# Window attention with convolutions: scores and attention on 64x64 quarters of TensorE in place of block-diagonal copies

## The edit

Scores: a matmul over 128 partitions and 98 columns against the block-diagonal kd becomes two matmuls over 64 partitions and 49 columns against k itself, each on one quarter (64 rows by 64 columns) of the array; four in a row take the four quarters. Attention: the same, with the transposed P itself in place of PT. Each has 96 matmuls and weight loads for a row instead of 48. The two row halves of the array write to two different PSUM banks, so the two halves of the softmax are now the two heads, and both are signalled at the end of the scores. The copies kd and PT, their DMAs and the clears of their zeros are gone. TensorE's order of a row becomes: v, the first half of q and k, the transposes of P of the row before, the second half of q and k, the attention of the row before, the scores. The first row of an image other than the first has v later, and the last row of all images but the last has no v. ScalarE, VectorE and GpSimd follow the new order, the normalised row xf gets a second buffer, the setup of the batch norm uses tensor_tensor with constants in SBUF instead of tensor_scalar, the scaling of attn_w goes to ScalarE, and GpSimd's clear of the taps moves behind the batch norm in pieces.

The core of the diff; the matching new orders of ScalarE and VectorE are left out:

```diff
@@ -57,6 +57,8 @@
     NP = len(PASSES)
+    QUARTERS = ((0, 0), (1, 1), (0, 1), (1, 0))
+    UNITS = KC * PAIRS
     TAP_GROUPS = -(-T // WB)
...
@@ -234,7 +229,7 @@
-        Pw = Pn[:, :, :, :, 0:T].rearrange("p (b r) o e k -> p b (r o e) k", b=2)
+        Pw = Pn[:, :, :, :, 0:T].rearrange("p r o e k -> p e (r o) k")
         S = ps[:, SB:SB + 2, 0:ROW].rearrange("p b (g k) -> p b g k", k=T)
...
@@ -324,41 +319,18 @@
-            def spread_k(i, r):
-                sp.wait_ge(qk_lo, i * R4 + 4 * r + KC)
-                for e in range(2):
-                    p = slice(DH * e, DH * (e + 1))
-                    sp.dma_start(kd_rows[p, :, :, e], k[p]).then_inc(k_spread, 16)
-            def spread_p(i, r):
-                if i == 0 and r == 0:
-                    sp.wait_ge(pads_zero, 6)
-                sp.wait_ge(pt_lo, i * R2 + 2 * (r + 1))
-                for e in range(2):
-                    p = slice(DH * e, DH * (e + 1))
-                    sp.dma_start(PT_rows[p, :, e], pt[p]).then_inc(p_spread, 16)
-            spread_k(0, 0)
             for kc in range(KC):
                 sp.dma_start(rows_of(xb[:, 0, kc], 4, N1), rows_of(x_v[0][:, kc], 4, N1)).then_inc(x_loaded, 16)
-            half = PIECES // 2
             for i in range(B):
-                for r in range(1, N1 + 1):
-                    if r < N1 or i + 1 < B:
-                        spread_k(i, r)
-                    spread_p(i, r - 1)
-                    if i and r <= 2:
-                        if r == 1:
-                            sp.wait_ge(res_done, (i + 1) * R2)
-                        store(i - 1, range((r - 1) * half, r * half))
-                    if i + 1 < B and r in (3, 4):
-                        if r == 3:
-                            sp.wait_ge(stored, i * PIECES * 16)
-                        load(i + 1, range((r - 3) * half, (r - 2) * half))
+                if i:
+                    sp.wait_ge(res_done, (i + 1) * R2)
+                    store(i - 1, range(PIECES))
+                if i + 1 < B:
+                    if i:
+                        sp.wait_ge(stored, i * PIECES * 16)
+                    else:
+                        sp.wait_ge(x_loaded, 16 * KC)
+                    load(i + 1, range(PIECES))
...
@@ -392,14 +363,19 @@
             m.then_inc(shift_drawn, 1)
-            nc.gpsimd.memset(taps_f32[:, DVE_CLEARS + ACT_CLEARS:], 0.0).then_inc(taps_zero, 1)
+            pool.wait_ge(bn_ready, 1)
+            for lo in range(DVE_CLEARS + ACT_CLEARS, TAP_WORDS, CLEAR):
+                m = nc.gpsimd.memset(taps_f32[:, lo:min(lo + CLEAR, TAP_WORDS)], 0.0)
+            m.then_inc(taps_zero, 1)
             def split_xn(i, r):
                 if r >= 2:
                     pool.wait_ge(v_done, i * R2 + 2 * (r - 1))
+                    pool.wait_ge(qk_done, i * R4 + 4 * (r - 1))
                 pool.wait_ge(xf_ready, KC * (i * R1 + r + 1))
-                whole = xf[:].rearrange("p k (j t) -> p k j t", t=T)
+                whole = xf[:, r % 2].rearrange("p k (j t) -> p k j t", t=T)
                 high, low = (xn[:, u, r % 2, :, :, 0:T] for u in range(2))
...
@@ -501,27 +477,27 @@
-            def scores_start(i, r):
-                pe.wait_ge(qk_lo, i * R4 + 4 * (r + 1))
-                pe.wait_ge(k_spread, (i * R1 + r + 1) * 2 * 16)
             def scores(i, r, g):
-                p, ob, w = g // 4, g // 2 % 2, g % 2
-                t = (2 * p + w) * T
-                b, s = p // 2, (p % 2 * KC + ob) * T2
-                if r and g % N2 == 0:
-                    pe.wait_ge(s_read, i * R2 + 2 * (r - 1) + b + 1)
+                ob, p = divmod(g, PAIRS)
+                pe.wait_ge(qk_lo, i * R4 + 4 * r + 2 * (ob + 1))
+                if r and g == 0:
+                    pe.wait_ge(s_read, i * R2 + 2 * r)
+                s = (p * KC + ob) * T
                 for n, (u, v) in enumerate(PASSES):
-                    m = nc.tensor.matmul(tokens(ps[DH * w:DH * (w + 1), SB + b, s:s + T2]), q[:, u, ob, t:t + DH],
-                                         kd[:, v, ob, :, 2 * p + w], start=(n == 0), stop=(n == NP - 1))
-                if g % N2 == N2 - 1:
-                    m.then_inc(s_done, 1)
+                    for e, w in QUARTERS:
+                        t = (2 * p + w) * T
+                        m = nc.tensor.matmul(ps[DH * w:DH * (w + 1), SB + e, s:s + T],
+                                             q[DH * e:DH * (e + 1), u, ob, t:t + DH],
+                                             k[DH * e:DH * (e + 1), v, ob, t:t + T],
+                                             start=(n == 0), stop=(n == NP - 1))
+                        if g == UNITS - 1 and n == NP - 1 and (e, w) in QUARTERS[2:]:
+                            m.then_inc(s_done, 1)
             def all_scores(i, r):
-                scores_start(i, r)
-                for g in range(2 * N2):
+                for g in range(UNITS):
                     scores(i, r, g)
...
@@ -543,17 +519,17 @@
-                pe.wait_ge(p_spread, (i * R1 + r + 1) * 2 * 16)
-                if i == 0:
-                    pe.wait_ge(taps_hi, TAPS_BY_ROW[min(r + 2, N1)])
-                    pe.wait_ge(taps_lo, TAPS_BY_ROW[min(r + 2, N1)])
+                pe.wait_ge(pt_lo, i * R2 + 2 * (r + 1))
+                pe.wait_ge(v_lo, i * R2 + 2 * (r + 1))
                 for j in range(N2):
                     for n, (u, v) in enumerate(PASSES):
-                        for ob in range(KC):
-                            to = ps[DH * ob:DH * (ob + 1), OB + j // WB, j % WB * T2:(j % WB + 1) * T2]
-                            m = nc.tensor.matmul(tokens(to), v_head(u, r * N2 + j, ob),
-                                                 PT[:, v, :, j // 2, ob, j % 2], start=(n == 0), stop=(n == NP - 1))
+                        for e, ob in QUARTERS:
+                            rows = slice(DH * e, DH * (e + 1))
+                            at = (j // 2 % 2 * KC + ob) * T2 + j % 2 * T
+                            m = nc.tensor.matmul(ps[DH * ob:DH * (ob + 1), OB + e, j * T:(j + 1) * T],
+                                                 v_head(u, r * N2 + j, ob)[rows],
+                                                 pt[rows, v, j // WB, at:at + T],
+                                                 start=(n == 0), stop=(n == NP - 1))
                 m.then_inc(pv_done, 1)
...
@@ -645,45 +621,38 @@
                     taps_here = TAPS_IN_ROW[r] if i == 0 and r < N1 else ()
-                    early = v_early(i, r)
-                    if r >= 2 and not early:
-                        attend(i, r - 2)
+                    if r < N1 and v_leads(i, r):
+                        project_v(i, r, 0)
+                        for g in taps_here[0:1]:
+                            build_taps(r, g)
+                        project_v(i, r, 1)
+                        for g in taps_here[1:]:
+                            build_taps(r, g)
                     if r < N1 or ahead:
                         project_qk(i, r, (0, 1))
-                    if r >= 2 and early:
-                        attend(i, r - 2)
-                    for e in early:
-                        project_v(i, r, e)
+                    else:
+                        convolve(i, range(CONV_BEFORE))
                     transpose_p(i, r - 1)
-                    if r < N1 and not early:
-                        project_v(i, r, 0)
                     if r < N1 or ahead:
                         project_qk(i, r, (2, 3))
-                    for g in taps_here[0:1]:
-                        build_taps(r, g)
+                    if r < N1 and not v_leads(i, r):
+                        for b in range(2):
+                            project_v(i, r, b)
+                    attend(i, r - 1)
                     if r < N1:
-                        if 1 not in early:
-                            project_v(i, r, 1)
-                        for g in taps_here[1:]:
-                            build_taps(r, g)
                         all_scores(i, r)
-                before = CONV_BEFORE if ahead else CONV_BEFORE + 1
-                convolve(i, range(before))
-                attend(i, N1 - 1)
-                convolve(i, range(before, CSTEPS))
+                convolve(i, range(0 if ahead else CONV_BEFORE, CSTEPS))
                 if ahead:
                     project_v(i, N1, 0)
                 transpose_conv(i, 0)
                 if ahead:
                     project_v(i, N1, 1)
                 transpose_conv(i, 1)
-                if ahead:
-                    scores_start(i, N1)
                 for r in range(N1):
                     if r + 2 < N1:
                         transpose_conv(i, r + 2)
                     if ahead:
-                        for g in range(*(SCORES_BY_ROW + (2 * N2,) * N1)[r:r + 2]):
+                        for g in range(*(SCORES_BY_ROW + (UNITS,) * N1)[r:r + 2]):
                             scores(i, N1, g)
...
@@ -780,10 +749,12 @@
```

(134 more changed lines are left out.)

## The program it belongs to

```python
# x: (32, 256, 56, 56) f32; windows of 7x7 = 49 pixels, 4 heads of 64 channels
xn = (x - bn_mean) * (bn_gamma / sqrt(bn_var + EPS)) + bn_beta
xw = windows(xn)                                  # 64 windows of 256 x 49 for each image
qk = einsum('oc,bchw->bohw', w_qk, xw)            # 512 outputs: q, k
v  = einsum('oc,bchw->bohw', w_v, xw)
attn  = softmax(einsum('bnqd,bnkd->bnqk', q, k) / 8)
x_spa = einsum('bnqk,bnkd->bnqd', attn, v)
# depthwise convolutions 3x3, 5x5, 7x7 of v inside each window
xc = x_spa * attn_w + c3 * c3_w + c5 * c5_w + c7 * c7_w + v
out = x + einsum('oc,bchw->bohw', w_proj, unwindow(xc))
```

## Baseline

| | before |
|---|---|
| median of 3 runs | 582.37 us (581.35 to 586.53) |
| profiled execution, its own time | 581.84 us |
| profiled execution, span of the slowest core (7) | 579.9 us |
| spans of the cores | 576.7 to 579.9 us |
| PE busy | 513.6 us (89%), 9557 matmuls |
| PEld (weight loads) busy | 394.3 us (68%), 9557 loads |
| DVE, ACT, POOL busy | 404.5 us (70%), 337.8 us (58%), 209.2 us (36%) |
| matmuls of the attention (L555), idle before them | 9.5 us, of which 6.9 us put down to the DMA PT<-pt |
| PT<-pt and kd<-k | 64 DMAs of 196 KB each, 3.7 and 3.4 us from issue to landing |

### Profiler output for the unedited kernel

The page is one execution under the profiler, slowest core; times in us unless marked ns, Lnnn a source line. Parts: engine busy times, 40 slices in busy tenths (PEclk is TensorE's granted clock), DMA queues, the critical chain, the costliest instruction groups (busy, mean ns, idle before and its releaser), DMA issues.

```text
span 579.8 us, 21190 instructions; the slowest of 8 cores (576.7 to 579.9 us)
## 1 busy us (share of the span) xinstructions
PE 513.6 (89%) x9557; PEld 394.3 (68%) x9557; DVE 404.5 (70%) x731; ACT 337.8 (58%) x593; POOL 209.2 (36%) x195
## 2 busy tenths in 40 slices
PE   0888888887998989998998999999998999998895
PEld 0566666665975767676975677677875767776862
DVE  8777666664589657765489666766489766764595
ACT  1768888885543666765443666765352666753431
POOL 9333333333055333543055333453054333431031
PEclk9989999999999999999999999999999999999998
DMA  7352465222000777433000577434000572223007
GB/s 182 64 141 58 95 165 134 58 58 58 5 1 1 208 209 192 121 94 78 3 1 1 177 219 199 136 70 100 4 3 0 172 209 71 58 65 80 2 1 222
DMA packets 44041, 53.88 MB, mean 93 GB/s; under 512 B 5680, under 2 KB 37424, under 8 KB 43952
## 3 DMA queue, kind: packets, MB, share of 16 engines
q1 hardware_dynamic: 43952, 52.53, 34.0%
HBM read 13.99 MB, written 12.85 MB: 46 GB/s over the span
## 4 chain that ended last, share of the span: by engine, by line
PE 48%; DVE 27%; ACT 9%; DMA 6%; POOL 4%; issue 3%; SPq 3%; POOLq 0%; DVEq 0%; ACTq 0%
PE ps L481 14%; PE ps L499 11%; DMA PT<-pt 6%; PE ps L579 6%; DVE xb L962 6%; PE ps L620 5%; PE ps L540 4%; POOL Pn L413 4%; PE ps L517 3%; DVE Pn L914 3%; DVE mx L912 3%; ACT xf L713 3%; DVE O L947 3%; PE ps L555 3%; PE ps L598 2%
## 5 line engine op out<-in xcount | busy, mean ns | idle before, releaser
L481 PE MATMUL ps<-xn,wqk 128*128 128x392 f16 x768 | 143.5, 335 | 0.6 <-DVE k L871 0.3
L413 POOL TENSOR_TENSOR Pn<-Pn,rs 128x392 f32<-128x392 f32 x64 | 55.3, 866 | 228.0 <-DVE rs L923 228.0
L481 PEld LDWEIGHTS ps<-xn,wqk 128*128 128x128 f16 x768 | 70.2, 97 | 54.4 <-issue 3.5
L499 PE MATMUL ps<-wv,xn 128*64 128x128 f16 x3072 | 98.0, 220 | 2.2 <-issue 2.2
L499 PEld LDWEIGHTS ps<-wv,xn 128*64 128x64 f16 x3072 | 88.0, 110 | 14.8 <-issue 13.7
L421 POOL TENSOR_TENSOR xc<-O,xc 128x392 f16<-128x392 f32 x47 | 43.2, 933 | 118.2 <-ACT xc L767 118.2
L620 PE MATMUL ps<-xc,wp 128*128 128x392 f16 x384 | 70.2, 333 | 5.8 <-DVE xb L962 5.5
L713 ACT ACTIVATE xf<-xb,bna 128x392 f32<-128x392 f32 x64 | 69.4, 1093 | 9.0 <-DVE bna L867 8.8
L733 ACT ACTIVATE vc<-ps 128x512 f16<-128x512 f32 x64 | 38.3, 599 | 52.1 <-PE ps L499 43.7
L555 PE MATMUL ps<-PT,vc 128*64 128x98 f16 x1536 | 53.1, 224 | 9.5 <-DMA PT<-pt 6.9
L555 PEld LDWEIGHTS ps<-PT,vc 128*64 128x64 f16 x1536 | 49.7, 154 | 13.4 <-DMA PT<-pt 8.1
(11 more groups left out here) (73 smaller groups left out, 712.9 us busy)
## 6 DMA issues: line engine op xcount, KB each, us to landing
kd<-k SPq DMA_DIRECT2D x64, 196.0 KB, 3.4
PT<-pt SPq DMA_DIRECT2D x64, 196.0 KB, 3.7
xb<-in_x SPq DMA_DIRECT2D x24, 392.0 KB, 6.6
out_x<-xb SPq DMA_DIRECT2D x24, 392.0 KB, 4.9
out_x<-xb SPq DMA_DIRECT2D x2, 980.0 KB, 5.9
xb<-in_x SPq DMA_DIRECT2D x2, 784.0 KB, 8.3
xb<-in_x SPq DMA_DIRECT2D x2, 588.0 KB, 7.3
out_x<-xb SPq DMA_DIRECT2D x2, 588.0 KB, 4.5
```

Of the source, the lines that this page charges most:

```text
L413: nc.gpsimd.tensor_tensor(Pw[:, b], Pw[:, b], rs[:, b].unsqueeze(2).broadcast_to([P, N2, T]), ALU.mult).then_inc(p_ready, 1)
L481: m = nc.tensor.matmul(tokens(ps[:, QKB + g % 2, 0:ROW]), wqk[:, u, kc, h * P:(h + 1) * P], xn[:, v, r % 2, kc, :, 0:T], start=(n == 0 and ...
L499: m = nc.tensor.matmul(ps[DH * e:DH * (e + 1), VB + b, j % WB * CP:(j % WB + 1) * CP], xn[:, u, r % 2, kc, j], wv[:, v, kc, e], start=(n = ...
```

## Expected

The prediction took TensorE to set the pace inside an image. Scores and attention -11 us, setup -7, waits for PT -6.9 and image ends +7.5 sum to about -17 us: 565 us, range 540 to 605.

## Measured

The edit cost 12.7% of the run time.

The changed kernel takes 658.07 us (median of three runs, 652.65 to 660.68) where the kernel before takes 582.02 us: 76 us more, and a ratio of the means of 1.127 (95% interval 1.116 to 1.138). The forecast was 565 us. Runs in which the cores of one die ran at a lower clock, such as a fourth one here at 681.96 us, are left out of all times.

What follows compares the result with a forecast made beforehand.

Steps and rivals of the forecast that it cites:

- Scores and attention gain 0.35 us a row if the quarters work side by side: TensorE's rows: scores fall to about 0.8 us, attention to about 1.5 us; 11 us less over 32 rows.
- The strongest way to the other side: TensorE's scores and attention: loads don't overlap or issue limits; rows grow 2.7 us, about 662 us; slower by over 1%: 0.24.
- The setup gains 7 us: Setup chain: VectorE's tensor_scalar (8.70 us) and the scaling (2.95 us) leave it; 7 of 11.65 us gained, the rest hidden.
- The waits of the attention for the DMA, 6.9 us, go: Attention on TensorE: its waits for PT, 6.9 us on the profile page, vanish.
- The end of an image has 2.5 us of idle time, three times: Image end, no v between scores and transposes: 2.15 us of projection covers 4.95 us; 7.5 us lost over three images.

## Afterwards

### Why the prediction was wrong

**The main cause.** TensorE runs out of instructions. The change doubles the matmuls and weight loads of scores and attention, and TensorE can't be fed with instructions as fast as the quarters work them off. Its idle time put down to "issue", in which the profile shows nothing that it waits for, rose from 6.4 to 53.7 us (median of the cores), where the kernel lost 76 us; 12 us of the rise lie in the first image and 35 us in the other three. With the quarters alone, put into the kernel before in its old order, the kernel took 618.8 us where it takes 583.2 us without them; the idle time at issue rose to 34.1 us, and TensorE's waits for the softmax's division from 4.2 to 14.7 us.

The instruction queue in the trace shows why. It brings packets of 16 KB (100 packets, 75 before; 25 more for 6144 more instructions), and from stop to stop TensorE works off one, two or more times 126 to 127 matmuls, each with its load, some 253 instructions. In all cores of the six profiled kernels two packets on this queue never start less than 3.23 us apart. In the changed kernel some 30 of the 100 follow each other within 3.8 us, before only about 5 of 75. One block every 3.3 us is 13 ns for an instruction. A score matmul with its load asks for two instructions in 10 ns, attention for two in 15 ns, v for two in 30 ns. Attention, scores and v stand in a row, 576 instructions in 5.4 us, so they empty more than a block before the next is there. The timeline has the stop: on core 4 a packet starts at 282.30 us and lands at 283.54 us, the matmuls of v break off after eleven at 282.8 us and go on at 285.00 us. All eight cores of the changed kernel have 298 such stops of over 0.5 us, and nine in ten of them end 1.24 to 1.57 us after a packet has landed.

What shows that it is the supply and not the quarters: half of this idle time, 26.6 of 52.8 us on core 7, comes before matmuls of v, which do not use the quarters. And with the same instructions in another order in 18 of the rows, where no more than two half stages of attention, scores or v follow each other before 12 instructions of the q and k projection (1.1 us) or the transposes, the five such rows of an image that follow another such row were left with almost none of these waits (two of 0.3 us in 120 rows), and the idle time at issue fell to 27.7 us. The kernel gained 8.3 us by that, and not 26, because that order has waits for data of its own.

The Trainium skill, Runtime: NRT & Kernel Launch, section "Instruction fetch mechanics", has instructions fetched in blocks of 16 KiB or 256 instructions, the next one while the current one runs. The packets and the 126 to 127 matmuls from stop to stop agree. The same section holds that the fetch stays hidden, because dispatch is slower than the fill; here the measurement differs, with 53.7 us of such waits.

**The rest is mostly the new order, in the first image.** That image ended (the last matmul of its output projection) at 184.6 us before, at 183.7 us with the quarters in the old order, and at 217.3 us with the whole change. So the 33 us are not lost by the quarters alone; it takes the new order with them. Idle time there grew by 20 us (waits for taps from 3.5 to 19.5 us, issue from 2.2 to 14.3 us, less other waits) and busy time by 14 us. The new order without the quarters was not run, so how much of this it would lose by itself is open. Three parts can be seen in a row of it, core 7 of the changed kernel (start us, length us; L475 is v, L442 the taps, L456 q and k, L516 the transposes of P):

```profile
70.11 1.53 PE L475 MATMUL ps<-wv,xn 128*64 128x128 f16 x48
74.89 1.05 PE L442 MATMUL ps<-xc 49*49 49x128 f16 x16 [3.25 <-DVE taps L938]
75.88 4.10 PE L456 MATMUL ps<-xn,wqk 128*128 128x392 f16 x12
79.78 1.46 PE L516 MATMUL ps<-ident,Pn 128*128 128x128 f32 x8
81.64 2.20 PE L456 MATMUL ps<-xn,wqk 128*128 128x392 f16 x12 [0.41 <-DVE q L838]
```

The second group of taps waits 3.25 us for VectorE's copy of the first, which stands behind its second bank of v (19.5 us over six rows, 3.5 us before). Then the same twelve matmuls take 4.10 us and later 2.20 us: after the idle time TensorE runs at the lower of its two levels (granted clock 0.50 from 75.8 to 79.9 us, 1.00 from 81 us on). The third part is issue again, 1.14 us just before these lines. Reading the taps ahead of that bank of v took the time from 658.1 to 648.8 us, and the end of the first image from 217.3 to 210.1 us. The rest of that image's loss, some 25 us, was read from the trace only; no run took it apart.

**Step by step.**

- *Scores and attention gain 0.35 us a row if the quarters work side by side.* They do, but the gain is 0.12 us for the scores (1.06 to 0.94) and 0.14 us for the attention (1.60 to 1.46), 8 us over 32 rows in place of 11. The step that failed is what the sum left out: it priced a stage by columns and loads and took the 6144 more instructions as free, and they brought 47 us more of idle time. At 1.06 and 1.6 us for 96 instructions each, 11 and 17 ns, the stages before were already near the pace of the supply, 13 ns, so there was little to win there and much to lose.
- *The strongest way to the other side: TensorE can't issue so many instructions, about 662 us.* This was named as the way to a slower kernel (chance 0.24 in all), with each matmul of scores and attention keeping the 22 and 33 ns that it took before. That its total is near the measured 658 us is luck: the matmuls run at 10 and 15 ns, TensorE stands still between blocks, and a good part of the loss is the first image, which this way did not contain.
- *The setup gains 7 us.* It gained 2.3 us (the first projection starts at 16.55 us, 18.84 before). The tensor_scalar of 8.70 us that was to go had ended with GpSimd's clear of the taps (14.24 and 14.20 us). With tensor_tensor in its place and the clear put later, VectorE's next instruction took 6.93 us and ended with the same clear (14.38 and 14.40 us). That the clear holds them up is read from these times; no run moved it away.
- *The waits of the attention for the DMA, 6.9 us, go.* They did: on core 7 the attention now waits only for issue (5.1 us) and for VectorE (1.2 us).
- *The end of an image has 2.5 us of idle time, three times.* Right in size: the transposes wait 6.6 us in all for the division, three times, up to 2.7 us. Before, they waited 4.1 us in 15 short waits, which the forecast did not take off.
- *The new order of the first image.* The prediction had no term for it, though the copies of the taps moved behind the second bank of v in the diff.

**The clock.** TensorE's granted clock over the span fell from 0.985 to 0.996 before to 0.896 to 0.952 after. Each core spent 60 to 94 us at the lower level of 1.2 GHz (granted clock 0.50), where before it was 4 to 18 us; on core 7 the mean is 0.54 in the 6 us after a stop of 2.63 us. Cores 0, 1, 6 and 7 of the profiled execution also stood at 0.81, between the two levels of 1.2 and 2.4 GHz, for some 150 us (core 7 from 251 to 381 us), and there a q and k half takes 2.59 us for 2.20. The other four cores and the other profiled kernels never did, and why is open. PE's busy time grew by 25 to 33 us on those four cores and by 8 to 22 us on the others, although the matmuls of scores and attention have fewer columns to stream. The lower clock is not the cause of the stops: core 4, at full clock from 264 to 288 us, stops there for 0.73, 0.39 and 2.20 us.

### What to carry to other kernels

Count instructions for each stage as well as columns: in this case, where some 253 matmuls and loads in a row needed less than 3.3 us, cutting matmuls into smaller pieces gave waits and not speed. Keep such stages apart with long matmuls between them, and look at the page for waits of TensorE that nothing released and that fall inside a loop of equal matmuls. When the order of one engine changes, follow each copy that another engine owes it: a copy that slides behind one more stage is a new wait.

### What the runs showed of the hardware

- Packets of the instruction queue start at least 3.23 us apart (all cores of six profiled kernels); one takes about 1.06 us, and after a stop TensorE goes on about 1.4 us after it has landed (medians, core 4 of the changed kernel).
- Four quarters stream and load side by side: 96 matmuls of 49 columns in 0.94 us, 10 ns each, with weight loads of 109 ns.
- Two VectorE instructions that ran into GpSimd's clear of the taps ended within 0.05 us of its end: a tensor_scalar of 8.70 us, and a copy of 6.93 us where its twin takes 0.28 us, although the clear was then in 13 pieces. The times alone show this; no run tested it.
